# Turning 64-row tiles in a two-layer attention kernel, with the PSUM banks dealt out anew

### What is the reference?

```python
# x: (2, 1024, 128) float32
x = x + layernorm(gated_linear_attention(layernorm(x)))     # 4 heads, chunks of 64, scanned
x = x + layernorm(two_layers(layernorm(x)))

def _layer(x, wqkv, qs, ksc, wo, lg, lb, w1, b1, w2, b2):   # run DEPTH = 2 times
    h = shift_token(x)                                      # half of the columns come one token late
    q, k, v = jnp.split(h @ wqkv, 3, axis=-1)               # 8 heads of 64
    q = l2norm(q) * qs
    k = l2norm(k) * ksc
    q, k = rotary_xpos(q, k)
    o = local_attention(q, k, v)                            # softmax; a token sees itself and at most 64 tokens back
    x = x + o @ wo
    h = shift_token(x)
    h = layernorm(h) * lg + lb
    a, g = jnp.split(h @ w1 + b1, 2, axis=-1)
    x = x + (a * gelu(g)) @ w2 + b2
    return x
```

### What was edited?

Three things change. Input, z and attention output are transposed as two 64-row halves, into banks 0 and 1, in most tiles (`whole_in`, `whole_z` and `whole_o` name the tiles that stay whole). Each tile now keeps one pair of banks, by its parity, for transposed q and k, scores, transposed probabilities and weighed values; v moves to bank 1, and q and k to banks 2 and 3. A wait is emitted only if its engine has not yet waited for that count of the semaphore, and some waits change their order. Transposed z and its copy come a step later, and earlier within it: on PE behind the transposed input, on ACT ahead of the exponentials. On POOL `normalise_z` moves ahead of `keep_values`.

```diff
-def wait(engine, semaphore, count):
-
-    if isinstance(count, int) and count <= 0:
-        return
-    engine.wait_ge(semaphore, count)
...
+    waited = {}
+
+    def wait(engine, semaphore, count):
+
+        if count > waited.get((engine, semaphore), 0):
+            waited[engine, semaphore] = count
+            engine.wait_ge(semaphore, count)
...
-        p_mix, p_qk, p_vo, p_turn, p_sc = (psum[:, i * 512:j * 512] for i, j in ((0, 1), (1, 3), (3, 4), (4, 6), (6, 8)))
+        p_mix, p_vo, p_qk = (psum[:, i * 512:j * 512] for i, j in ((0, 1), (1, 2), (2, 4)))
+        p_tile = [psum[:, i * 512:(i + 2) * 512] for i in (4, 6)]
...
+        def out_bank(t):
+
+            return 3 if t < 5 else 1
+
+        def whole_in(l, n):
+
+            return n < (3 if l else 6)
+
+        def whole_o(l, n):
+
+            return n > NT - 4 or (l == 0 and n < 2)
+
+        def whole_z(n):
+
+            return n > NT - 8
...
                     staged(mix_values, k, par, 0)
+                    staged(normalise_z, k, par, -3)
                     staged(keep_values, k, par, 0)
-                    staged(normalise_z, k, par, -3)
                     staged(rotate_add, k, par, 2)
...
+            def mix_bank_read(beside=()):
 
                 for product, readers in (("x", ("xnt_ready",)), ("gate", ("kabs_ready", "gmin_ready")), ("y", ("yn_ready",)),
                                          ("in", ("ht_ready",)), ("wo", ("mid_ready",)), ("z", ("z_ready",))):
-                    for reader in readers:
+                    for reader in readers if product not in beside else ():
                         wait(pe, s[reader], issued[product])
+                if "o" not in beside:
+                    wait(pe, s["ot_ready"], o_both[0])
...
+                def out_bank_read():
+
+                    wait(pe, s["vcur_ready"], issued["v"])
+                    wait(pe, s["ot_ready"], issued["o"])
+                    if l == 0:
+                        wait(pe, s["ogt_ready"], issued["og"])
+
                 def transpose_in(n, par):
+
                     N = base + n
                     free_bank(n, "hid_ready", NG * NJ - 4)
                     if l == 0:
@@ -951,13 +983,22 @@
                             pe.wait_ge(s["z_ready"], base)
                         pe.wait_ge(s["ffn_ready"], 2 * NG * (l - 1) + {0: 1, 2: 2, GROUP: 2 * NG}[n])
                     mix_bank_read()
+                    if not whole_in(l, n):
+                        out_bank_read()
                     issued["in"] += 1
-                    pe.transpose(p_mix[:, 0:P], tile_of(stream[l], n), ident).then_inc(s["xtr_done"], 1)
+                    if whole_in(l, n):
+                        pe.transpose(p_mix[:, 0:P], tile_of(stream[l], n), ident).then_inc(s["xtr_done"], 1)
+                        return
+                    in_both[0] = issued["in"]
+                    for w in range(2):
+                        r = slice(w * W, (w + 1) * W)
+                        ins = pe.transpose(bank[w][:, 0:W], tile_of(stream[l], n)[r, :], ident[r, r])
+                    ins.then_inc(s["xtr_done"], 1)
...
                     wait(pe, s["qr_ready"], N + 1)
-                    wait(pe, s["on_ready"], issued["pv"])
-                    wait(pe, s["qkt_ready"], issued["qkt"])
-                    if N < 3:
+                    wait(pe, s["on_ready"], N - 1)
+                    if n == 1 and l:
+                        pe.wait_ge(s["ffn_ready"], 2 * NG * l)
+                    if N == 1:
+                        pe.wait_ge(s["og1_ready"], NP)
+                        pe.wait_ge(s["osq_ready"], NP)
+                    if N == 0:
                         wait(pe, s["atm_ready"], NP)
                         wait(pe, s["kdtok_ready"], NP)
                         wait(pe, s["u0_ready"], NP)
                         wait(pe, s["u1_ready"], NP)
-                    issued["qkt"] += 1
                     for c in range(2 * PAIRS):
                         at = par * 2 * INNER + c * P
                         for w in range(2):
                             r = slice(w * W, (w + 1) * W)
-                            ins = pe.transpose(p_turn[:, w * 512 + c * W:w * 512 + (c + 1) * W], qr[r, at:at + P], ident[r, r])
+                            ins = pe.transpose(p_tile[par][:, w * 512 + c * W:w * 512 + (c + 1) * W], qr[r, at:at + P], ident[r, r])
                     ins.then_inc(s["qkt_done"], 1)
...
-                    free_bank(n, "ffn_ready")
                     if l == 0 and n == 0:
                         pe.wait_ge(s["cast_consts"], 2)
-                    wait(pe, s["pt_ready"], N)
                     wait(pe, s["qkt_ready"], N + 1)
-                    if N == 0:
-                        pe.wait_ge(s["osq_ready"], NP)
-                        pe.wait_ge(s["og1_ready"], NP)
...
                 def weigh_values(n, par):
                     N = base + n
-                    wait(pe, s["qkt_ready"], issued["qkt"])
-                    wait(pe, s["on_ready"], issued["pv"])
-                    issued["pv"] += 1
+                    wait(pe, s["pt_ready"], N + 1)
...
+                    if whole_o(l, n):
+                        wait(pe, s["ht_ready"], in_both[0])
+                        wait(pe, s["z_ready"], z_both[0])
+                        for c in range(PAIRS):
+                            ins = pe.transpose(p_vo[:, c * P:(c + 1) * P], o_n[:, c * P:(c + 1) * P], ident)
+                        ins.then_inc(s["ot_done"], 1)
...
+                    wait(pe, s["mid_ready"], issued["wo"])
+                    o_both[0] = issued["o"]
                     for c in range(PAIRS):
-                        ins = pe.transpose(p_vo[:, c * P:(c + 1) * P], o_n[:, c * P:(c + 1) * P], ident)
+                        for w in range(2):
+                            r = slice(w * W, (w + 1) * W)
+                            ins = pe.transpose(bank[w][:, P + c * W:P + (c + 1) * W], o_n[r, c * P:(c + 1) * P], ident[r, r])
...
-                    mix_bank_read()
+                    mix_bank_read(() if whole_z(n) else ("in",))
                     issued["z"] += 1
-                    pe.transpose(p_mix[:, 3 * P:4 * P], zn[:, par * P:(par + 1) * P], ident).then_inc(s["zt_done"], 1)
+                    if whole_z(n):
+                        pe.transpose(p_mix[:, 3 * P:4 * P], zn[:, par * P:(par + 1) * P], ident).then_inc(s["zt_done"], 1)
+                        return
+                    z_both[0] = issued["z"]
+                    for w in range(2):
+                        r = slice(w * W, (w + 1) * W)
+                        ins = pe.transpose(bank[w][:, 3 * P:3 * P + W], zn[r, par * P:(par + 1) * P], ident[r, r])
+                    ins.then_inc(s["zt_done"], 1)
...
                 def attn_step(k, par, scored=True):
                     if scored:
                         staged(scores, k, par, 0)
                     staged(transpose_in, k, par, 3)
+                    staged(transpose_z, k, par, -4)
                     staged(transpose_o, k, par, -1)
                     staged(project_qk, k, par, 2)
                     staged(transpose_qk, k, par, 1)
                     staged(transpose_probs, k, par, 0)
                     staged(project_o, k, par, -1)
                     staged(project_v, k, par, 1)
-                    staged(transpose_z, k, par, -3)
                     staged(weigh_values, k, par, 0)
...
+                    turned = both(0, 0, W)
+                    act.activation(h_t[0:D // 2, at:at + P].rearrange("p (i x) -> p i x", i=2), turned[0:D // 2], ACT.Copy)
+                    act.activation(h_t[D // 2:P, at + 1:at + 1 + P].rearrange("p (i x) -> p i x", i=2), turned[D // 2:P], ACT.Copy
                                    ).then_inc(s["ht_ready"], 1)
...
-                    act.activation(o_t[:, :], p_vo[:, :], ACT.Copy).then_inc(s["ot_ready"], 1)
+                    if whole_o(l, n):
+                        act.activation(o_t[:, :], p_vo[:, :], ACT.Copy).then_inc(s["ot_ready"], 1)
+                        return
+                    act.activation(o_t[:, :].rearrange("p (c i x) -> p i c x", i=2, x=W),
+                                   both(0, P, 3 * P).rearrange("p i (c x) -> p i c x", x=W), ACT.Copy
+                                   ).then_inc(s["ot_ready"], 1)
...
+                    staged(copy_z_t, k, par, -4)
...
-                    staged(copy_z_t, k, par, -3)
```

More of the change, by code:

```diff
@@ L251, in block_banks @@
         def block_banks(i):
-            return ((1, 2), (6, 7), (4, 5), (1, 2))[i] if i < 4 else ((6, 7), (4, 5))[i % 2]
+            return ((2, 3), (4, 5), (6, 7), (2, 3))[i] if i < 4 else ((4, 5), (6, 7))[i % 2]
         def product_bank(g, half):
-            return 7 if (g, half) == (NG - 1, 1) else 3
+            return 7 if (g, half) == (NG - 1, 1) else 1
         def added_bank(m, g, half):
-            return 1 + half if (m, g) == (DEPTH - 1, NG - 1) else product_bank(g, half)
```

(78 more changed lines are left out.)

7 lines of the change are left out of this document (4 added, 3 removed).

### What does the profiler show before the change?

One profiled execution on the slowest core, in us unless ns is written; L12 is line 12 of the kernel. 1 busy time (PEld: TensorE's weight loads), 2 busy tenths in 40 slices (PEclk: granted clock), 3 DMA queues, 4 the chain that ended last, 5 costly groups with the idle time before them and its releaser, 6 DMA issues. The chain is left out here.

```text
span 417.3 us, 14510 instructions
## 1 busy us (share of the span) xinstructions
PE 394.4 (95%) x5363; PEld 267.4 (64%) x5363; DVE 336.0 (81%) x717; ACT 302.1 (72%) x658; POOL 288.7 (69%) x284
## 2 busy tenths in 40 slices
PE   5989999989999999999999998999999999999994
PEld 2566765657667676766665575677666767666564
DVE  4878877999889998999654568898998999864676
ACT  3878879677788888788764256788788878875424
POOL 2587898998888888777715256768777787761425
PEclk9999999999999999999999999999999999999998
DMA  7840000000000000000000000000000000000012
GB/s 198 308 110 4 4 2 3 2 3 3 14 8 17 9 8 11 14 8 9 9 12 9 0 2 2 9 9 13 10 9 8 16 9 8 14 6 14 11 34 63
DMA packets 21059, 10.45 MB, mean 25 GB/s; under 512 B 13252, under 2 KB 20224, under 8 KB 20992
## 3 DMA queue, kind: packets, MB, share of 16 engines
q1 hardware_dynamic: 20384, 9.32, 8.2%
q10 hardware_dynamic: 608, 0.21, 0.2%
HBM read 6.38 MB, written 1.05 MB: 18 GB/s over the span
## 5 line engine op out<-in xcount | busy, mean ns | idle before, releaser
L679 PE MATMUL psum<-wqkv_sb,h_t 128*128 128x512 f32 x192 | 93.4, 597 | 0.0
L476 POOL TENSOR_TENSOR qr<-rot 128x1024 f32<-128x1024 f32 x32 | 75.8, 2368 | 23.0 <-DVE rot L2131 18.6
L485 POOL TENSOR_TENSOR qr<-qr,inv 128x1024 f32<-128x1024 f32 x32 | 60.9, 1902 | 26.2 <-ACT inv L1481 26.2
L2139 DVE TENSOR_REDUCE ss<-sq 128x16 f32<-128x1024 f32 x32 | 38.9, 1216 | 14.1 <-ACT sq L1470 14.1
L2159 DVE TENSOR_REDUCE neg_max<-psum 128x4 f32<-128x512 f32 x64 | 41.2, 685 | 5.1 <-PE psum L679 3.7
L679 PE MATMUL psum<-z_t,w_sb 128*128 128x512 f32 (+1 forms) x96 | 44.7, 595 | 0.0
L1497 ACT ACTIVATE probs<-probs 128x512 f32<-128x512 f32 x62 | 38.0, 631 | 7.5 <-DVE probs L2166 6.7
L679 PEld LDWEIGHTS psum<-wqkv_sb,h_t 128*128 128x128 f32 x192 | 31.6, 191 | 17.4 <-issue 16.4
L1441 ACT ACTIVATE gelu<-psum,columns 128x512 f32<-128x512 f32 (+1 forms) x24 | 16.4, 685 | 34.4 <-PE psum L679 34.4
L2131 DVE TENSOR_TENSOR rot<-psum,cos_t 128x1024 f32<-128x1024 f32 x32 | 39.1, 1221 | 2.7 <-PE psum L679 1.9
L2166 DVE TENSOR_TENSOR probs<-psum,neg_max 128x512 f32<-128x512 f32 x62 | 39.7, 680 | 0.2
(11 more groups left out here) (157 smaller groups left out, 922.9 us busy)
## 6 DMA issues: line engine op xcount, KB each, us to landing
wqkv_sb<-in_L_ffn_wqkv SPq DMA_DIRECT2D x1, 1536.0 KB, 9.6
hcat<-middle SPq DMA_DIRECT2D x32, 32.0 KB
hcat<-middle SPq DMA_DIRECT2D x32, 31.8 KB
out_x<-pong SPq DMA_DIRECT2D x7, 128.0 KB, 1.8
x_in<-in_L_attn_x SPq DMA_DIRECT2D x2, 384.0 KB, 4.1
w_sb<-in_L_ffn_w SPq DMA_DIRECT2D x1, 682.0 KB
cos_base<-rotary_cos SPq DMA_DIRECT2D x1, 512.0 KB, 5.0
sin_base<-rotary_sin SPq DMA_DIRECT2D x1, 512.0 KB, 6.0
```

The costliest lines, as they stand in the source:

```text
L476: pool.tensor_tensor(o, a, b[:, :, ::-1, :], ALU.add).then_inc(s["add_ready"], 1)
L485: pool.tensor_tensor(a, a, inv[:, :].unsqueeze(2).to_broadcast([P, 2 * AH, DH]), ALU.mult).then_inc(s["qr_ready"], 1)
L679: return pe.matmul(o, w, m, start=start, stop=stop, skip_group_check=skip)
L2139: dve.tensor_reduce(ss[:, 0:4 * AH:2], sq[:, :].rearrange("p (h e) -> p h e", e=DH), AX.X, ALU.add).then_inc(s["ss_ready"], 1)
```

### What were the times without the change?

| | before |
|---|---|
| median of 3 runs | 419.57 us |
| the profiled execution | 419.19 us, span 417.3 us |
| PE busy | 394.4 us (95%) |
| DVE busy | 336.0 us (81%) |
| ACT busy | 302.1 us (72%) |
| POOL busy | 288.7 us (69%) |
| 110 to 130 us, one stretch of layer 0 | PE 20.00, DVE 18.64, ACT 16.61, POOL 17.64 of 20 us |
| granted TensorE clock | 1.00 in every stretch of the layers |

### What did the forecast say?

The prediction took a VectorE and ScalarE loop of 8.17 us to bound the layers' steps, leaving most of TensorE's saving idle. From 419.6 us it took off 2.6 us (2.0 in steps, 0.6 outside): 417.0 us, range 413.5 to 420.0.

### What happened to the run time?

New time over old: 0.9934, so faster.

The kernel takes 416.47 us after the change (416.08 to 416.95, 4 runs), beside 419.42 us for the kernel before in the same comparison: ratio 0.9934, 95% interval 0.9916 to 0.9951, so 2.1 to 3.5 us faster. The profiled execution has a span of 414.8 us; before it was 417.3 us with 14510 instructions.

A forecast was written before the change was run, and what follows sets the result against it.

The forecast's parts named there:

- A loop of VectorE and ScalarE: In the layers, a loop repeating after 8.17 us, none of its operations shortened, so most of TensorE's saving becomes idle time.
- TensorE touches the loop at the maxima: In layer steps, TensorE's scores end at 325.52 and the maxima start at 325.60; 0.08 us gained per saturated step.
- some 25 steps: Saturated steps in the layers, each taken to gain 0.08 us, 2.0 us together.
- 6.9 us of TensorE: Work saved by split transposes in the layers: 4.6 us for o, 1.3 for the input, 1.0 for z.
- 0.6 us is taken for them outside the steps: Gain claimed for waits dropped in the recurrent stage and the drains: 0.6 us.
- the size of a split tile: Eight 64-row transposes of o on TensorE were to take about 0.45 us, 0.19 us less than whole ones.
- ends in a tie: On ScalarE, z's copy uses 0.19 us left before the exponentials; earlier copies begin about as much earlier.
- as the forecast feared: In layer steps, o's transposes might start no earlier because they wait for o_n, which would help lose the tie.
- the forecast's way to a slower kernel: Tie lost: exponentials 0.15 us later in the 18 steps with z, about 421.5 us; chance of slower 0.14.

### Why was the prediction right in the time and wrong in the cause?

The time of 417.0 us (413.5 to 420.0) was forecast and 416.47 us measured. The main cause of the gain is the waits that TensorE no longer repeats, which the forecast had left almost unpriced. On the kernel before, dropping repeated waits on every engine and nothing else gave 417.29 us (ratio 0.9950, 0.9933 to 0.9966); on TensorE alone 417.92 us (0.9962, 0.9947 to 0.9977); on all engines but TensorE 419.67 us, no gain. These waits also decide what the rest is worth. With banks and order as in the changed kernel, splitting the transposes lengthens the time from 418.72 to 422.50 us when every wait is emitted; when repeated ones are dropped it shortens it from 417.06 to 416.47 us, with overlapping intervals.

- *A loop of VectorE and ScalarE lasts as long as TensorE's step, so most of TensorE's saving turns into idle time.* Right that a loop ends the saving; but after the change it is another loop, and it runs through TensorE. VectorE finishes o_n (the weighed values, divided by their row sums) 2.06 us after the sum of squares, TensorE transposes it from 2.11 us on, projects q and k of a later tile, transposes those of the next one from 4.42 us on, and ScalarE copies them from 5.18 us on. Then follow ScalarE's copy of the probabilities and the squares, and the next sum of squares, 8.06 us after the last. Splitting did not shorten it: o's transposes take 0.46 instead of 0.64 us, but those of q and k start at 4.42 us in both kernels. Before, this copy had to wait for the exponentials until 5.28 us; afterwards it waits for TensorE alone.
- *TensorE touches the loop at the maxima, by about 0.08 us per step.* Right in place and size: the maxima start 1.97 us after the sum of squares instead of 2.11, and the nine steps from tile 21 to 30 fall from 8.160 to 8.082 us. Wrong in number: not some 25 steps gain but mainly the 15 of two stretches, 0.65 + 0.70 = 1.35 us instead of 2.0; tiles 18 to 21 ran at 8.06 to 8.14 us per step already.
- *The removed work is the split transposes, 6.9 us of TensorE; the dropped waits come on top without a price, since no row prices them, and 0.6 us is taken for them outside the steps.* This step failed, although the size of a split tile was right (0.45 us forecast, 0.46 measured). With the repeated waits dropped and nothing else changed, steps are 8.097 us. With splits, banks and order changed but every wait emitted, they are 8.302 us and the kernel takes 422.50 us, slower than before. And rows did count them: 811 wait instructions on TensorE, 20 in a step of layer 1, with a median of 51 ns, though none tells what they cost the kernel.
- *The copy of z, moved ahead of the exponentials, ends in a tie.* Right, with about 0.1 us to spare, and only in the whole set. The exponentials start 4.04 us after the sum of squares, in steps without z's copy after 3.88; the copy of q and k behind them starts after 5.18 us either way, because it waits for TensorE's transposes. With whole transposes the exponentials start at 4.25 us, the copy follows 1.05 us behind them at 5.30, and the steps take 8.164 us. This is what the split transposes are good for here: they pay for z's new place. o's transposes start no earlier, as the forecast feared, but they end earlier, so that their copy starts 2.62 instead of 2.81 us after the sum of squares; it takes 0.60 us from two banks as from one. So the forecast's way to a slower kernel is the one that whole transposes take. With every wait emitted the loss comes by another: o's transposes start at 2.30 us and those of q and k at 4.61.
- *Nothing was forecast for the entry of layer 1, and 0.6 us for recurrent stage and drains.* The entry lost 1.05 us: the first split input waits 0.78 us for ScalarE to copy v out of the bank that both now use. With whole transposes the same two steps take 16.52 instead of 17.65 us. The drains gained 0.60 + 0.54 us, by the new banks and order, and the recurrent stage 0.60 us. These misses and the smaller gain of the steps nearly cancel. That the total fits is luck.

Why were TensorE's waits overlooked? TensorE was drawn as busy for 20.00 of 20 us, and neither its busy time nor the timeline shows a wait. The Trainium skill, Perfetto Trace Analysis, "Summary: the profiler window per engine type", says that a TensorE record ends at an estimated time and that a sequencer's semaphore wait is hidden. The first agrees with this case: 509 wait instructions fewer on TensorE moved the time by 1.6 us, though it had been drawn without a gap. The second holds here only in part: wait instructions have records of their own under the line of the helper that emits them, on TensorE before the change 811 of 51 ns (median) to 2461 ns.

### What carries over to other kernels?

Count the waits that an engine issues for counts it has already seen, above all on an engine whose row is full: the timeline leaves them out, but the profile counts them under the line that emits them. As long as counts only grow, dropping them changes no order, and it is worth a run by itself. When two buffers are moved into one PSUM bank, look at the ends of the pipeline as well as its steady steps: here the steady steps hid the new dependence and the entry of a layer paid 1 us for it. When several edits come together, cross them: here the moved banks, the new order and the split transposes together cost 3 us until the repeated waits were dropped.

### What did the runs show that was not expected?

With split transposes and every wait emitted, two wait instructions between two short transposes put the second off by 0.13 us, about 65 ns each (an estimate from these rows). At that price the 509 dropped from TensorE in the kernel before would be 33 us; they gave 1.6 us, 3 ns each. So most of them must have stood where TensorE would have lost the time anyway; this was not shown one by one. On VectorE, ScalarE and GpSimd 152 dropped wait instructions gave nothing in the layers (8.176 us per step). And the split transposes, 0.18 us shorter per tile of o, made the kernel 3.8 us slower when all waits were emitted (418.72 to 422.50 us): TensorE then issues 22 wait instructions in a step instead of 17 (5 in the changed kernel), some of them ahead of o's transposes, and transposes q and k 4.61 us after the sum of squares instead of 4.42.
